# A transformer layer on one core: where odd tiles' output products are accumulated

**Profile.** How to read it: one execution, slowest core, us unless ns; L and a number is a source line. 1 busy time by engine, 2 the same in 40 slices (tenths; PEclk the granted TensorE clock), 3 DMA queues, 4 the chain that set the end, 5 groups by cost and what they waited for, 6 DMA issues and landing times.

```text
span 741.6 us, 11238 instructions
## 1 busy us (share of the span) xinstructions
PE 711.9 (96%) x3494; PEld 588.6 (79%) x3494; DVE 565.6 (76%) x1166; ACT 379.2 (51%) x962; POOL 381.8 (51%) x373
## 2 busy tenths in 40 slices
PE   7999999999999999999999999999999879999994
PEld 6788878878887888788788878887878657888873
DVE  7588858867886787588768867885458878998897
ACT  4375526634642565274536535552656565655642
POOL 4575426443552555175426434542335545689885
PEclk9999999999999999999999999999999999999997
DMA  9523027104600560252035103400920002212103
GB/s 297 164 66 107 0 92 214 65 0 142 207 20 7 145 208 0 66 170 85 0 113 170 28 0 95 152 0 28 314 69 1 1 1 57 86 50 72 29 11 113
DMA packets 44901, 63.91 MB, mean 86 GB/s; under 512 B 4462, under 2 KB 23278, under 8 KB 44878
## 3 DMA queue, kind: packets, MB, share of 16 engines
q1 hardware_dynamic: 44878, 63.62, 27.5%
HBM read 52.67 MB, written 10.95 MB: 86 GB/s over the span
## 4 chain that ended last, share of the span: by engine, by line
PE 85%; DVE 7%; issue 2%; POOL 2%; ACT 2%; DMA 0%; POOLq 0%; DVEq 0%; ACTq 0%
PE psum L486 20%; PE psum L488 20%; PE psum L487 20%; PE psum L618 7%; PE psum L704 5%; PE psum L705 5%; PE psum L727 2%; PE psum L726 2%; DVE stats L1251 1%; DVE xacc L1387 1%; PE psum L492 1%; PE psum L506 1%; ACT probs L906 1%; POOL o_sum L1211 1%; DVE xprobs L1377 1%
## 5 line engine op out<-in xcount | busy, mean ns | idle before, releaser
L1148 POOL TENSOR_TENSOR probs<-probs,rowinv 128x512 f32<-128x512 f32 x64 | 76.5, 1195 | 247.4 <-DVE rowinv L1448 247.4
L1397 DVE STREAM_TRANSPOSE pt<-probs 32x128 f32<-32x128 f32 x560 | 168.9, 302 | 13.9 <-POOL pt_lo L1159 7.1
L906 ACT ACTIVATE probs<-probs,negmax 128x128 f32<-128x128 f32 x256 | 99.9, 392 | 137.9 <-DVE negmax L1442 137.9
L486 PE MATMUL psum<-wo_hi,at_hi 128*128 128x512 f32 x256 | 101.0, 394 | 6.7 <-DVE xacc L1387 6.1
L486 PE MATMUL psum<-xt_hi,wq_hi 128*128 128x512 f32 x256 | 103.4, 404 | 0.0
L488 PE MATMUL psum<-xt_hi,wq_lo 128*128 128x512 f32 x256 | 99.9, 390 | 0.0
L487 PE MATMUL psum<-xt_lo,wq_hi 128*128 128x512 f32 x256 | 99.8, 390 | 0.0
L488 PE MATMUL psum<-wo_hi,at_lo 128*128 128x512 f32 x256 | 99.7, 390 | 0.0
L487 PE MATMUL psum<-wo_lo,at_hi 128*128 128x512 f32 x256 | 99.7, 389 | 0.0
L1387 DVE TENSOR_TENSOR xacc<-psum,xacc 128x512 f32<-128x512 f32 x64 | 44.1, 690 | 72.5 <-PE psum L488 72.5
L1159 POOL TENSOR_TENSOR pt_lo<-pt,pt_hi 128x512 fp32r<-128x512 f32 x56 | 72.1, 1287 | 27.5 <-ACT pt_hi L962 27.5
(11 more groups left out here) (149 smaller groups left out, 1541.4 us busy)
## 6 DMA issues: line engine op xcount, KB each, us to landing
wq_raw<-in_L_attn_w_q SPq DMA_DIRECT2D x8, 1024.0 KB, 5.5
wo_raw<-in_L_attn_w_o SPq DMA_DIRECT2D x8, 1024.0 KB, 8.0
u_zn<-zeros_gu SPq DMA_DIRECT2D x16, 344.0 KB, 6.4
unpacked_w<-u_q SPq DMA_DIRECT2D x8, 688.0 KB, 7.8
gw<-unpacked_w SPq DMA_DIRECT2D x20, 256.0 KB, 3.5
unpacked_w<-u_q SPq DMA_DIRECT2D x6, 512.0 KB, 6.8
u_q<-in_L_ffn_gate_qweight SPq DMA_DIRECT2D x8, 344.0 KB, 6.0
u_q<-in_L_ffn_up_qweight SPq DMA_DIRECT2D x8, 344.0 KB, 4.0
```

Source lines behind the costliest of these rows:

```text
L486: pe.matmul(dst, a_hi, b_hi, start=start, stop=False)
L906: e = act.activation(probs[:, t % 2, j, :], probs[:, t % 2, j, :], ACT.Exp, bias=negmax[:, t % 2, j:j + 1], accum_out=rowsum[:, t % 2, j:j ...
L1148: pool.tensor_tensor(probs[:, t % 2], probs[:, t % 2], rowinv[:, t % 2, :].unsqueeze(2).to_broadcast([P, HG, P]), ALU.mult).then_inc(prob_ ...
L1397: turned = dve.transpose(pt[keys, :, queries], probs[queries, t % 2, :, keys])
```

**Timings so far.**

| | before |
|---|---|
| median of three runs | 743.27 us (743.22 to 745.25) |
| the profiled execution, its own time | 743.42 us |
| its span in the trace | 741.6 us |
| TensorE matmuls busy | 711.9 us, 96% |
| VectorE busy | 565.6 us, 76% |
| ScalarE busy | 379.2 us, 51% |
| GpSimd busy | 381.8 us, 51% |
| mean granted TensorE clock | 0.994 of full speed |

**Computes.**

```python
def reference(x, ctx, w_q, w_k, w_v, w_o, gate.., up.., down..):
    # x, ctx: 8 x 128 x 512; 32 query heads of 128, 8 key/value heads (4 query heads share one)
    x = x + causal_attention(layernorm(x), w_q, w_k, w_v) @ w_o
    x = x + softmax(ctx @ layernorm(x).T / 8 over ctx's own order) @ ctx     # cross attention
    x = x + (silu(n @ Wg) * (n @ Wu)) @ Wd        # n = layernorm(x), 4-bit weights, 1376 wide
    return x
```

**Modification.** In the looped groups, the output product of an odd tile is accumulated in `BK_T` and that of an even tile in `BK_O`, as before. Each product then waits for the add of two tiles before, not of one. The last group keeps the one bank and its wait, and its first turn waits for the add of the last tile of the loop.

```diff
+        def out_bank(g, u):
+            return BK_T if g is not LAST and u % 2 else BK_O
...
-                pe.wait_ge(o_added, step + u + PRIME)
+                pe.wait_ge(o_added, step + u + PRIME - (g is not LAST))
                 for j in range(HG):
-                    mm = passes(psum[:, BK_O, :], at_hi[:, u % 2, j, :], at_lo[:, u % 2, j, :],
+                    mm = passes(psum[:, out_bank(g, u), :], at_hi[:, u % 2, j, :], at_lo[:, u % 2, j, :],
                                 wo_hi[:, j, :], wo_lo[:, j, :], j == 0, j == HG - 1)
                 mm.then_inc(o_done, 1)
...
                         u = t - 1
+                        if u == 0:
+                            pe.wait_ge(o_added, step + PRIME)
                         pe.wait_ge(prob_ready, step + u + 1)
...
                 dve.wait_ge(o_done, g * NB + u + 1 + PRIME)
-                dve.tensor_tensor(xacc[:, u, :], psum[:, BK_O, :], xacc[:, u, :],
+                dve.tensor_tensor(xacc[:, u, :], psum[:, out_bank(g, u), :], xacc[:, u, :],
                                   ALU.add).then_inc(o_added, 1)
```

**Effect.** The kernel now needs 1.1% less time.

| | before | after |
|---|---|---|
| median | 743.35 us (743.22 to 745.25, 4 runs) | 735.38 us (735.28 to 735.50, 4 runs) |
| ratio | | 0.9891 (95% interval 0.9878 to 0.9903) |
| profiled execution, its span | 743.42, 741.6 us | 735.36, 733.6 us |
| TensorE matmuls busy | 711.9 us | 710.6 us |
| mean granted TensorE clock | 0.994 | 0.994 |

The kernel became 8.0 us faster, 1.1%. (With a fourth run the median of the kernel before is 743.35 us, and not the 743.27 of three.) The times of one kernel fall into two groups some 1.5 us apart, as in 19 more runs of the kernel before (742.8 to 743.3 and 744.6 to 745.8 us), so that a median of a few runs can lie between them. TensorE runs the same 3,494 matmul instructions as before. Of the gain, 6.1 us had been listed as idle time in the seven groups; most of the rest had been counted as busy, as the part on the size says.

What follows compares the result with a forecast made beforehand. The prediction took TensorE to set the pace in the looped groups. Seven groups at 1.1 us give 7.8 us, and 743.3 less 7.8 is 735.5 us, with a range of 734.6 to 737.3 us.

Steps and rivals of the forecast that it cites:

- The main cause: In the looped groups TensorE sets the pace and waits for VectorE's add at one product per group, seven in all, 6.1 us.
- The one place: Slot 9, without a projection, where tile 6's product directly follows tile 5's; in all other slots the bank split changes nothing.
- The wait, not the bank: With tile 5 in the other bank, tile 6's product waits for tile 4's add, done a slot earlier; start 94.55 to 93.52.
- The size: Per looped group, 1.03 us from the earlier start plus 0.08 us from the slow first pitch; seven at 1.1 give 7.8 us.
- Nothing behind it: After tile 6's product in the looped groups, the next waits have one to two microseconds to spare; none replaces the removed one.
- The way to the other side: Without the loop's pauses the granted clock falls some 3% over roughly 485 us, costing 15 us, near 750 us; slower: chance 0.03.

**Why the prediction was right.**

**The main cause.** TensorE sets the pace of the seven looped groups, and it stood still once in each, before tile 6's output product, because that product used the bank from which VectorE was still adding tile 5's and so had to wait for that add. With two banks and the wait loosened it starts one pitch after its neighbour (a pitch, 0.23 us here, is the time from the start of one matmul to the start of the next). A group went from 69.18 to 68.05 us, the last group begins 7.95 us earlier, and the kernel went from 743.35 to 735.38 us. With only tile 5 moved to the second bank the profiled span was 733.6 us, the same as with all odd tiles moved; with only tiles 1, 3 and 7 moved the time was 743.40 us, unchanged.

**The one place.** The prediction said that only the slot without a projection matters, since elsewhere a projection or a value product lies between two output products and covers the add. That was right: with the other three odd tiles moved and six waits loosened, but not tile 6's, the kernel took 743.40 us, 1.0001 of the time before (0.9990 to 1.0011).

**The wait, not the bank.** It counted the bank only as what lets the wait be loosened. Right: two banks with the old wait took 743.50 us, with the seven waits of 0.88 us still there.

**The size.** It took the pause by the starts of the matmuls and not by the idle time that the trace gives: 1.03 us later than one pitch, and 0.08 us for a slow first matmul, 1.11 us for a group and 7.8 us in all. Measured: 1.13 us for a group, 8.0 us in all. The idle time as listed, 6.1 us for seven, would have given 737.2 us, 1.8 us too much. The difference is the overlap: a matmul's record, whose end is modelled, lasts 0.39 us and the next starts after 0.23, so a pause also loses the 0.16 us by which two of them overlap, and the first matmul after it adds 0.08; 0.88 + 0.16 + 0.08 is 1.12. The slow start is a little more than 0.08: from tile 6's first matmul to the first of tile 7's values it is 2.82 us in the kernel before (94.55 to 97.37) and 2.72 in the kernel after (93.48 to 96.20).

**Nothing behind it.** It expected the next needs to be met 1 to 2 us ahead (its own rows give 1.0 and 2.5). In the trace after, the low half of tile 6's input ended at 92.45 us for a start at 93.48, and the low half of the probabilities for tile 7's values at 93.75 for a start at 96.20. TensorE then has no idle time at all in the 68 us stretches of the loop, and the stages behind moved as a whole, by 8.0 us.

**The way to the other side.** It gave a small chance to a granted clock that falls by some 3% when the pauses go, a figure for which it names no row. The clock did not fall: 1.00 in every stretch of the loop, before and after, and 0.994 over both spans.

**The gap and the bank.** The Trainium skill, in "Perfetto Trace Analysis", section "Identifying Performance Opportunities", says that the same gap repeating on the engine that should be saturated can mean that SBUF or PSUM lacks room for the next tile. This case agrees: seven gaps of 0.88 us, gone with one more bank. It is "can mean" here too, since with one bank and the values of tile 7 moved into the gap 4.1 of the 8.0 us were gained. The page "PSUM — Partial Sum Buffer" of the Trainium skill, section "PSUM bank collisions raise a hardware error", says that the hardware does not hold back one engine while another uses the same bank, so the program must do it with semaphores. The runs fit that so far: the pause followed the semaphore's count and not the bank, since with two banks and the old count it was there. No run here let two engines meet in a bank.

**What to carry to other kernels.**

When the pacing engine waits for a short evacuation only now and then, look for the place in its order where two products that share a buffer stand next to each other: here only that place paid for a second buffer, or for other work put between. Size such a pause by the starts of the instructions around it, not by the idle time listed, which leaves out the overlap that the pause breaks. Before counting on the whole gain, check when each of the next needs was met; here they had 1.0 and 2.4 us to spare, and all of the pause came back.

**What the runs showed that was not expected.**

The first matmul after the pause is slow even when the pause is short. After 0.88 us of idle time in the kernel before, the first pitch was 0.31 us where 0.23 is usual; after 0.16 us, with the values of tile 7 put into the pause, it was 0.34, and the three matmuls took 0.81 us and not 0.68. The granted clock was 1.00 over both groups, so the stretches show no change of the clock that would account for it.

The weight loads of TensorE (PEld) offer a candidate. Two of them in the kernel before, that of tile 5's last matmul (which starts at 93.29) and that of tile 6's first (94.55), then the one of the values' first matmul (93.74) in the kernel with the values in the pause:

```profile
93.06 0.19 PEld L488 LDWEIGHTS psum<-wo_hi,at_lo 128*128 128x128 f32 x1
94.52 0.19 PEld L486 LDWEIGHTS psum<-wo_hi,at_hi 128*128 128x128 f32 x1 [1.27 <-issue]
```
```profile
93.73 0.19 PEld L486 LDWEIGHTS psum<-pt_hi,v_hi 128*128 128x128 f32 x1 [0.58 <-POOL pt_lo L1157]
```

In the stream a load starts 0.23 us ahead of its matmul; after the pause it starts only 0.03 and 0.01 us ahead, so no load was made during the wait. From the start of that load to the start of the second matmul it is 0.34 us (94.52 to 94.86) and 0.35 us (93.73 to 94.08), nearly the same though the pitches differ. This points to the load of the weights, but no run tested it.
